# Attention loops on TensorE: two steps per pass, score products first, then value products

### What does this kernel compute?

```python
# block 0: 16 heads of 16, all 1024 x 1024 scores of each head
scores = jnp.einsum('bhqd,bhkd->bhqk', q, k) * SCALE
attn = jax.nn.softmax(scores, axis=-1)
out = jnp.einsum('bhqk,bhkd->bhqd', attn, v)
...
# block 1: 16 query heads on 4 key heads, rotary, causal
scores = jnp.einsum('bhqk,bhsk->bhqs', Q, K) / jnp.sqrt(jnp.float32(k))
scores = jnp.where(causal[None, None], scores, -jnp.inf)
A = jax.nn.softmax(scores, axis=-1)
Y = jnp.einsum('bhqs,bhsk->bhqk', A, V)
```

### Which lines change?

The loop of the attentions on TensorE goes over two steps at a time. One pass holds `scores_t(s)`, the maxima work due by step s + 1, `scores_t(s + 1)`, and then the value products of the two steps. The number of products, their operands, the buffers, `pv_lag` and the programs of the other engines are as before.

```diff
-                for s in range(-len(tiles), NS + 6):
+                for s in range(-len(tiles) // 2 * 2, NS + 6, 2):
                     if 0 <= s < NS:
                         scores_t(s)
-                    while n < len(ring) and ring[n][0] <= s:
+                    while n < len(ring) and ring[n][0] <= s + 1:
                         _, _, kind, i = ring[n]
...
                         n += 1
-                    if pv_lag <= s < NS + pv_lag:
-                        pv(s - pv_lag)
+                    if 0 <= s < NS:
+                        scores_t(s + 1)
+                    for t in (s, s + 1):
+                        if pv_lag <= t < NS + pv_lag:
+                            pv(t - pv_lag)
```

### Where does the old version spend its time?

The page is one execution under the profiler, slowest core; times in us unless marked ns, Lnnn a source line. Parts: engine busy times, 40 slices in busy tenths (PEclk is TensorE's granted clock), DMA queues, the critical chain, the costliest instruction groups (busy, mean ns, idle before and its releaser), DMA issues.

```text
span 918.7 us, 14116 instructions
## 1 busy us (share of the span) xinstructions
PE 853.9 (93%) x5196; PEld 558.0 (61%) x5196; DVE 585.5 (64%) x892; ACT 466.2 (51%) x905; POOL 358.4 (39%) x448
## 2 busy tenths in 40 slices
PE   7879999999879999998899999898999999999994
PEld 5623333333668677776644443377788888888883
DVE  5689999994376777765567777355644544544444
ACT  4137888888465646632046676744433333333423
POOL 3221114420115445334245455330336555655632
PEclk9859999999999999998869999997999999999998
DMA  8877720100002000000983000000111011010001
GB/s 242 173 195 141 124 62 9 63 1 3 1 1 95 1 1 0 1 1 21 266 138 96 25 1 3 1 2 0 70 70 37 33 69 69 1 69 1 0 1 46
DMA packets 22184, 49.02 MB, mean 53 GB/s; under 512 B 5252, under 2 KB 9540, under 8 KB 20836
## 3 DMA queue, kind: packets, MB, share of 16 engines
q0 software_dynamic: 11040, 31.27, 13.7%
q1 hardware_dynamic: 10932, 16.79, 6.9%
q10 hardware_dynamic: 144, 0.07, 0.0%
HBM read 36.58 MB, written 13.63 MB: 55 GB/s over the span
## 4 chain that ended last, share of the span: by engine, by line
PE 67%; DVE 15%; ACT 6%; issue 5%; DMA 4%; POOL 2%; SPq 1%; ACTq 0%; DVEq 0%; POOLq 0%
PE PS L555 37%; PE PS L849 10%; PE PS L831 9%; DVE mx L924 6%; PE PS L800 5%; ACT pt L890 3%; DVE stats L333 2%; DMA q_t<-scr_q 1%; DVE f_g L1341 1%; PE PS L805 1%; PE PS L819 1%; ACT g_hi L1249 1%; DMA wraw<-in_w_attn 1%; PE PS L812 1%; DVE x_res L389 1%
## 5 line engine op out<-in xcount | busy, mean ns | idle before, releaser
L924 DVE TENSOR_REDUCE mx<-PS 128x2 f32<-128x1024 f32 (+1 forms) x224 | 246.6, 1109 | 38.1 <-PE PS L800 17.3
L890 ACT ACTIVATE pt<-PS 128x512 f32<-128x512 f32 x448 | 222.9, 550 | 88.5 <-PE PS L831 88.5
L1836 DVE TENSOR_TENSOR m_glo<-m_g,m_ghi 128x512 fp32r<-128x512 f32 x64 | 82.6, 1290 | 127.6 <-ACT m_ghi L1816 127.6
L849 PE MATMUL PS<-pt,vaug 128*32 128x256 f32 (+1 forms) x1664 | 140.2, 387 | 1.9 <-ACT o_t L899 0.9
L1852 POOL TENSOR_TENSOR m_sw<-m_s,wb 128x512 f32<-128x512 f32 x64 | 82.7, 1292 | 138.2 <-ACT m_s L1682 112.3
L1682 ACT ACTIVATE m_s<-PS 128x512 f32<-128x512 f32 x64 | 38.3, 598 | 166.4 <-PE PS L555 166.4
L831 PE MATMUL PS<-q_t,k_t 64*128 64x512 f32 x448 | 108.8, 481 | 7.7 <-ACT pt L890 6.2
L800 PE MATMUL PS<-k_t,q_t 64*128 64x512 f32 (+1 forms) x448 | 97.5, 432 | 9.1 <-DVE mx L924 7.1
L831 PEld LDWEIGHTS PS<-q_t,k_t 64*128 64x128 f32 x448 | 43.1, 187 | 102.0 <-ACT pt L890 83.9
L555 PE MATMUL PS<-xhi,w_hi 128*128 128x512 f32 x256 | 100.9, 394 | 0.0
L555 PE MATMUL PS<-xhi,w_lo 128*128 128x512 f32 x256 | 100.6, 393 | 0.0
(11 more groups left out here) (241 smaller groups left out, 1476.1 us busy)
## 6 DMA issues: line engine op xcount, KB each, us to landing
stage<-in_w_f POOLq DMA_DIRECT2D x7, 1536.0 KB, 7.1
k_t<-scr_k POOLq DMA_DIRECT2D x6, 512.0 KB, 6.8
stage<-in_w_f POOLq DMA_DIRECT2D x6, 512.0 KB, 3.8
k_t<-scr_k POOLq DMA_DIRECT2D x8, 256.0 KB, 4.3
scr_k<-parts SPq DMA_DIRECT2D x8, 256.0 KB, 3.8
q_t<-scr_q POOLq DMA_DIRECT2D x8, 256.0 KB, 7.7
q_t<-scr_q POOLq DMA_DIRECT2D x4, 512.0 KB, 6.2
q_t<-scr_q POOLq DMA_DIRECT2D x2, 1024.0 KB, 11.7
```

The source lines that it names most:

```text
L849: m = pe.matmul(PS[32 * j:32 * j + 32, 7, lo - 256 * half:256], vaug[:, kt, w:w + 32], pt[:, s % 4, par, lo:hi], start=kt == 0, stop=s + 1 ...
L890: act.activation(pt[:, s % 4, par, q0:HALF], PS[:, 4 + (2 * s + par) % 3, q0:HALF], ACT.Exp, scale=0.25).then_inc(s_e, 1)
L924: dve.tensor_reduce(mx[:, u % 4, qt:qt + 5:4, kh], PS[:, 2 * (n % 2):2 * (n % 2) + 2, 0:w], AX.X, ALU.max).then_inc(s_max, 1)
L1836: dve.tensor_tensor(m_glo[:, k % 3, :], m_g[:, k % 2, :], m_ghi[:, k % 3, :].bitcast(F32), ALU.subtract)\
```

### How fast was the old version?

| what | value |
|---|---|
| time, median of 3 runs | 919.8 us (919.61 to 925.29) |
| the profiled execution: its own time, its span | 920.87 us, 918.7 us |
| PE busy | 853.9 us (93%) |
| DVE busy | 585.5 us (64%) |
| ACT busy | 466.2 us (51%) |
| POOL busy | 358.4 us (39%) |
| line 831 (`scores_t`), first to last start | 56.8 to 600.4 us, in two stretches |
| line 849 (`pv`), first to last start | 61.7 to 602.1 us, in two stretches |

### What was expected?

A ring of score product and exponential, 1.25 us a step, was taken to set the pace. 22 us in the first attention and at most 22 in the second, about half taken off, left 23 us: 943 us, range 928 to 958.

### Faster or slower?

The kernel now needs 7.2% more time.

The change made the kernel slower: 989.3 us (median of 4 runs, 978.79 to 991.26) against 920.0 us before (median of 4), a ratio of 1.0716 (95% interval 1.0631 to 1.0801). The forecast was 943 us, 928 to 958: the direction came true, the size was some three times too small.

The account below looks back on a forecast made before the run.

Parts of the forecast that it names:

- The ring of the ordinary pass: Attentions' steady part: score product, exponential, next score product take 1.25 us a step; paired, the second waits, about 0.25 idle.
- The one step that it read: Attentions' steady step in the profile before: score product at 181.43, exponential at 182.03, read as 1.25 us a step.
- its sum: Both attentions' loss: 64 x 0.34 = 22 us in the first, at most 48 x 0.45 = 22 in the second.
- Two value products in a row: End of each pass: 0.33 + 2 x 0.64 = 1.61 us, expected to cost less, without a change of operand shape.
- the discount: Both attentions: about half taken off the summed loss, leaving 23 us.
- The discount's reason: Both attentions: shorter causal steps, maxima rows and output tiles falling into idle time, cheaper paired value products; about half off.
- The second attention, at most 22 us: Second attention, before about half was taken off: 48 x 0.45 = 22 us at most, from pairs of 2.97 us.
- The pass of 2.97 us at a lag of 3: Second attention: second exponential waits for the pass's first value product, 1.72 us, so 2.97 a pair.
- the buffer wait: Second attention: second exponential waits until the first value product frees its buffer, 0.33 + 0.64 + 0.1 + 0.55 + 0.1 = 1.72 us.
- The clock, which the prediction left at 1.00: TensorE in the second attention: the prediction has no term for a granted clock and gives no size for it.

### Why was the prediction wrong?

The main cause of the measured outcome is the second attention, which grew from 139.3 to 190.7 us (51.4 of the 68 us). There the pairs meet a lag of 3 steps between a score product and its value product, so that one pass in every unit (a pair of heads and 512 queries) holds the last value product of a unit and the first of the next, with the evacuation of the output between them. With a lag of 2 in its place the second attention took 156.1 us, and its clock stayed up. An estimate further down splits the 51.4 us about evenly between new waits and a low granted clock of TensorE, which falls at the units' ends.

**The ring of the ordinary pass: right.** The prediction said that the second score product of a pass must still wait for the exponential that frees its bank, at 1.25 us, about 0.25 idle. The trace shows 1.25 us and 0.28 idle. (The one step that it read had taken 1.34 us, most others 1.25; and by its own 2.86 and 2.97 against 2.5 us a pair costs 0.36 and 0.47 more, where its sum has 0.34 and 0.45. Both are small beside the miss.)

**Two value products in a row: the size was off, to the good side.** 2 x 0.64 us went into the pass, which gave 2.86; the two took 1.07, and the pass 2.69. That they would cost less was said, without a size. The Trainium skill ("TensorEngine Tiling (Array Packing)", section "Key Properties") states that changing the tiling mode drains TensorE; this trace agrees as far as it goes, with 0.64 us for one group behind score products and 1.07 for two groups in a row.

**The first attention, some 11 us after the discount: 17.1 us.** With the pairs in the first attention alone the kernel took 19 us more than before (941.95 against 922.7 us). The discount's reason failed: rows and output tiles were to fall into the new idle time. They did the opposite. Pulled into one pass with two maxima tiles, they stand in line for two slots, and the output's transpose waits 1.12 us for VectorE (13.4 us over the first attention; none of its products waited so before); the pass at a unit's end takes 4.09 us, an ordinary one 2.69.

**The second attention, at most 22 us: 51.4 us.** This is the step that failed. The pass of 2.97 us at a lag of 3 was nearly right (567.90 to 570.92, 3.02 us), but it was taken for every pass, and the passes at units' ends were not walked through. With two more buffers of exponentials the second attention took 180.2 us, so the buffer wait, on which the prediction built, was worth 10.5. With a lag of 4 on top, which ends the split of a pass between two units, it took 161.2: another 19.0. Of these the wait for the evacuation is only a small part: at the full clock a unit of 8 steps took 12.81 us with the split and 12.52 without, and 15.31 where the clock fell in it. The remaining 22 us are pairs without a split, with six buffers, a lag of 4 and a slow start; single steps at a lag of 4 were not run, so that how much of them is the pairs is open. With a lag of 2 and four buffers it took 156.1 us paired and 152.9 unpaired (139.3 in the kernel before), and the kernels 956.5 and 932.3 us: there both kernels wait for the masks, and pairs add 3 us. Of odd lags only 3 was run.

**The clock, which the prediction left at 1.00.** In three executions with a split pass (four buffers, six buffers, four buffers with extra products) the clock of the second attention's later part was 0.80 to 0.88; in the five without a split (the kernel before, pairs in the first attention alone, single steps at a lag of 2, pairs at lags of 2 and 4) it was 0.96 to 1.00, with two falls in the single steps at a lag of 2. Three 8-step units of the kernel after, from evacuation to evacuation:

```profile
574.07:587.63 13.56, 11.29 (x99) 5.07 (x99) 8.34 (x11) 7.80 (x18) 5.90 (x9) 0.98 0.01 2
587.63:604.29 16.66, 14.51 (x99) 6.32 (x99) 8.50 (x11) 7.80 (x18) 5.91 (x9) 0.70 0.01 1
604.29:619.70 15.41, 13.49 (x99) 5.77 (x99) 8.44 (x11) 7.80 (x19) 5.96 (x9) 0.78 0.01 2
```

The columns are the length, the busy time of the five engines, the clock, and the DMA engines' share and rate. The same 8 steps took 11.06 us before. So the pairs' waits cost 2.5 us a unit at nearly the full clock, and the low clock another 1.9 to 3.1. An estimate from these rows: eight such units make 20 us of waits; eight units of 4 steps, 5.9 us each before and 6.5 once at the full clock, make another 5; the remaining 26 of the 51 us go with the clock. Runs of the one kernel point the same way: those of 987 to 989 us span had a mean clock of 0.924 to 0.925 over the whole kernel, the one of 977 us had 0.940.

The clock goes between its two levels of 2.4 and 1.2 GHz here without any long pause: at one unit's end it was down within 0.7 us of a wait of 0.99 us for VectorE, and before the wait of 0.57 us for the evacuation began. The value product between the two took 0.62 us, where the same one took 0.41 a unit earlier, at the full clock. The last line is a window of 0.5 us, with its clock of 0.55:

```profile
586.34 0.28 PE L812 MATMUL PS<-ident,nmp 128*16 128x128 f32 x1 [0.99 <-DVE mx L927]
...
586.98 0.62 PE L849 MATMUL PS<-pt,vaug 128*32 128x128 f32 x4
588.16 1.08 PE L849 MATMUL PS<-pt,vaug 128*32 128x256 f32 x8 [0.57 <-ACT o_t L902]
...
587.00:587.50 0.50, 0.50 (x6) 0.14 (x4) 0.00 (x0) 0.00 (x0) 0.00 (x0) 0.55 0.00 0
```

So this wait for the evacuation cannot be what set off this fall. At 604 us it came in the same place; at 560 and 621 us 0.8 to 1.0 us behind the second wait; and at 575 and 636 us both waits brought none. With six buffers and a lag of 3 the same two waits brought a fall at two of six units' ends. The Trainium skill ("TensorE: Matmul & The Clock Gate", section "A second HAM failure mode: psum-queue depth-cycling") describes a kernel whose frequent short idles between groups of products made the clock oscillate between the two levels; the kernel after agrees with it (0.98, 0.70 and 0.78 in three units in a row), while pairs at a lag of 2, with a wait of 1.35 us in each 8-step unit, kept 1.00. What exactly brings the fall stays open. The wait of 0.99 us without the other, at a lag of 4, did not bring it; the one of 0.57 us alone was not tried; and with single steps at a lag of 2 two of six waits of 1.5 us stood right ahead of a fall. That the clock was kept without the split is thus shown by the runs at lags of 2 and 4; by what way the split lowers it is not shown.

### What carries over to other kernels?

When a loop over an in-order engine is unrolled by two, the phases that were offset by a lag are regrouped: write out one pass at the boundary of the outer loop, not the steady pass alone, and see whether a pass holds the last use and the first reuse of one buffer. An even lag keeps them in different passes here. Work that fed another engine evenly should not be bunched when it has just two slots: its waits come back on the engine that issues it, and short waits can come with a lower clock on top of their own time: by the estimate above, half of the second attention's loss here.

### What did the runs show of the hardware?

- The granted clock fell within 1 us of waits of 0.99 us (at 587 us in the kernel after) and 1.5 us (at 554 us with single steps at a lag of 2), not of many us, and the same waits in other units brought no fall. TensorE's busy share does not tell the cases apart: 80% busy at 1.00 with a lag of 2, 81% at 1.00 with a lag of 4, 84% at 0.81 in the change.
- TensorE can be busy nearly all the time at the low level and stay there: 51.95 of 56 us at 0.50, from 485 to 541 us in the kernel with extra products.
- Additional matmuls in each pass, which raised the busy share of the later part to 87% (141.46 of 162 us), left the clock at 0.80 and made the kernel some 32 us slower still (1021.8 against 989.3 us).
- Two groups of eight value products took 1.07 us in a row, one group alone 0.64.
